# Moving later terms of an attention sum behind the next sum's first terms, and exponentials ahead of a negation, in a fused convolution and attention kernel

**Profiler page.** How to read it: one execution, slowest core, us unless ns; L and a number is a source line. 1 busy time by engine, 2 the same in 40 slices (tenths; PEclk the granted TensorE clock), 3 DMA queues, 4 the chain that set the end, 5 groups by cost and what they waited for, 6 DMA issues and landing times.

```text
span 1986.5 us, 34723 instructions
## 1 busy us (share of the span) xinstructions
PE 1846.8 (93%) x10715; PEld 1784.7 (90%) x10715; DVE 1713.3 (86%) x3155; ACT 1343.8 (68%) x3499; POOL 983.5 (50%) x1554
## 2 busy tenths in 40 slices
PE   7998888889999999999999999999999999999985
PEld 7988888888999899999999999999999999999975
DVE  5667777897888998999998888998988987899999
ACT  5676655556777667777777777767777767777653
POOL 3444454444555455455545555555455554554533
PEclk8999888899999999999999999999999999999988
DMA  7765554466666666666676667666666677666553
GB/s 220 201 190 136 163 140 115 129 165 180 169 183 179 178 172 184 176 186 187 183 187 179 184 175 187 185 185 184 186 179 185 176 209 184 174 170 169 146 141 90
DMA packets 86441, 343.18 MB, mean 173 GB/s; under 512 B 10410, under 2 KB 10484, under 8 KB 86260
## 3 DMA queue, kind: packets, MB, share of 16 engines
q1 hardware_dynamic: 49396, 238.19, 35.6%
q0 software_dynamic: 36864, 102.78, 28.0%
HBM read 219.03 MB, written 19.14 MB: 120 GB/s over the span
## 4 chain that ended last, share of the span: by engine, by line
PE 57%; DVE 31%; issue 5%; ACT 4%; POOL 2%; DMA 1%; DVEq 0%; ACTq 0%; SPq 0%; POOLq 0%
PE banks L575 53%; DVE hist_all L1059 13%; DVE banks L1059 7%; DVE end_terms L1019 2%; DVE mid_terms L1012 2%; DVE banks L992 2%; DVE mid_terms L1013 2%; PE banks L681 1%; DVE factors L1042 1%; PE banks L626 1%; ACT end_hi L870 1%; ACT end_lo L871 1%; POOL mid_lo L1198 1%; DMA hist_all<-in_x 1%; PE banks L669 1%
## 5 line engine op out<-in xcount | busy, mean ns | idle before, releaser
L1198 POOL TENSOR_TENSOR mid_lo<-mid_terms,mid_hi 128x392 fp32r<-128x392 f32 x512 | 545.5, 1082 | 288.3 <-DVE factors L1042 227.2
L575 PE MATMUL banks<-mid_hi,w_hi 128*128 128x378 f32 (+1 forms) x1536 | 561.3, 365 | 88.5 <-DVE hist_all L1059 64.8
L575 PE MATMUL banks<-end_hi,end_weight 128*128 128x378 f32 (+1 forms) x3072 | 604.3, 347 | 11.2 <-DVE banks L992 11.0
L575 PEld LDWEIGHTS banks<-end_hi,end_weight 128*128 128x128 f32 x3072 | 551.8, 194 | 16.6 <-issue 15.9
L1211 POOL DMA_DIRECT2D end_lo<-end_terms x256 | 227.6, 889 | 621.3 <-ACT end_lo L871 608.5
L575 PE MATMUL banks<-mid_lo,w_hi 128*128 128x378 f32 (+1 forms) x1536 | 525.4, 342 | 0.0
L575 PE MATMUL banks<-mid_hi,w_lo 128*128 128x378 f32 (+1 forms) x1536 | 524.8, 342 | 0.0
L575 PEld LDWEIGHTS banks<-mid_hi,w_hi 128*128 128x128 f32 x1536 | 294.9, 192 | 117.7 <-DVE hist_all L1059 87.5
L1059 DVE SCALAR_TENSOR_TENSOR hist_all<-hist_all,factors 128x784 f32<-128x784 f32 x368 | 387.6, 1053 | 3.6
L883 ACT ACTIVATE banks<-banks,conv_bias 128x784 f32<-128x784 f32 x217 | 192.3, 886 | 226.6 <-PE banks L575 226.1
L1059 DVE SCALAR_TENSOR_TENSOR banks<-hist_all,factors,banks 128x784 f32<-128x784 f32 x311 | 322.4, 1037 | 5.5
(11 more groups left out here) (91 smaller groups left out, 1727.8 us busy)
## 6 DMA issues: line engine op xcount, KB each, us to landing
end_weight<-end_weights SPq DMA_DIRECT2D x256, 768.0 KB, 4.2
end_lo<-end_terms POOLq DMA_DIRECT2D x256, 392.0 KB, 4.0
hist_all<-in_x SPq DMA_DIRECT2D x32, 392.0 KB, 5.0
out<-hist_all SPq DMA_DIRECT2D x32, 392.0 KB, 5.5
end_weights<-hist_all SPq DMA_DIRECT2D x8, 768.0 KB, 4.0
hist_all<-in_L_conv_conv_w SPq DMA_DIRECT2D x8, 576.0 KB, 4.6
hist_all<-in_L_conv_ih_w SPq DMA_DIRECT2D x1, 48.0 KB
hist_all<-in_L_conv_hh_w SPq DMA_DIRECT2D x1, 48.0 KB
```

Source lines behind the costliest of these rows:

```text
L575: mm = nc.tensor.matmul(bank[:, o0 * HALF:o1 * HALF], w[:, row, :], terms[:, (o0 + row - 1) * HALF:(o1 + row - 1) * HALF], start=fresh and ...
L1198: nc.gpsimd.tensor_tensor(mid_lo[t.n % 2][:, m, :], mid_terms[t.n % 2][:, m, :], mid_hi[t.n % 2][:, m, :].bitcast(f32), ALU.subtract).then ...
```

**Starting point.**

| | before |
|---|---|
| median of 3 runs | 1982.28 us (1979.91 to 1985.13) |
| the profiled execution: time, span | 1988.26 us, 1986.5 us |
| mean granted TensorE clock | 0.97 |
| TensorE matmuls busy | 1846.8 us (93%) |
| VectorE busy | 1713.3 us (86%) |
| ScalarE busy | 1343.8 us (68%) |
| GpSimd busy | 983.5 us (50%) |
| chain that ended last | PE 57%, DVE 31%, issue 5%, ACT 4%, POOL 2% |

**Computes.**

```python
for idx in range(L):                                     # L = 8
    x = relu(conv3x3(x, conv_w[idx]) + conv_b[idx])
    seq = x.mean((-2, -1))
    ht, ct = dsu(seq, ht, ct)                            # two small linear cells, tanh/sigmoid
    if idx != 0:
        hx, cx = ht[0], ct[0]                            # of image 0
        k = k * dsu(k, hx, cx)
        v = v * dsu(v.mean((-2, -1)), hx, cx)[..., None, None]
    # attention
    q = x.mean((-2, -1))
    w = softmax(q . k / sqrt(128))                       # over the idx earlier layers
    x = x + sum_u w[u] * v[u]                            # "the sum": idx terms of 128x784
    k, v = append(k, q), append(v, x)
```

**Change tried.** On VectorE, the tails of a sum beyond the first two run after the factors and first terms of the next task's sum, if that next task has tails of its own, and no sum of image 0 runs in the slot; the counting of semaphores is split for that, the tails getting one of their own. On ScalarE, the two instructions that round and negate the end terms are separated, and in slots without work of image 0 the exponentials stand between them.

```diff
+FIRST_TAILS = 2
...
+def count_links():
+
+    links = tails = 0
+    for t in ATTENDING:
+        t.links, t.tails = links, tails
+        links += 1 + (t.layer if t.leads or t.head == t.layer else t.head + 1)
+        tails += 0 if t.leads else max(0, t.layer - 1 - t.head)
...
             def round_end(t):
...
-                terms = end_terms[t.n % DEPTH][:, :, :]
-                nc.scalar.activation(end_hi[t.n % 2][:, :, :], terms, ACT.Copy)
-                nc.scalar.activation(end_lo[t.n % 2][:, :, :], terms, ACT.Copy, scale=-1.0).then_inc(end_rounded, 1)
+                nc.scalar.activation(end_hi[t.n % 2][:, :, :], end_terms[t.n % DEPTH][:, :, :], ACT.Copy)
+
+            def negate_end(t):
+
+                nc.scalar.activation(end_lo[t.n % 2][:, :, :], end_terms[t.n % DEPTH][:, :, :], ACT.Copy,
+                                     scale=-1.0).then_inc(end_rounded, 1)
...
                     round_end(cur)
                 if behind and behind.layer and slot > SCRATCH_FREE:
                     exponentials(behind)
+                if alone and cur is not None:
+                    negate_end(cur)
                 if lead:
                     own_relu("seq", lead)
                 if updates:
                     own_cells("upd", lead3)
                 if not alone and cur is not None:
                     round_end(cur)
+                    negate_end(cur)
...
                 for u in range(first, end):
-                    dve.wait_ge(link, t.links + 2 + u)
+                    if t.blends and u > t.head:
+                        dve.wait_ge(tail_link, t.tails + u - t.head)
+                    else:
+                        dve.wait_ge(link, t.links + 2 + u)
...
-                    ins.then_inc(link if u < l - 1 else attended, 1)
+                    if u == l - 1:
+                        ins.then_inc(attended, 1)
+                    elif t.blends and u >= t.head:
+                        ins.then_inc(tail_link, 1)
+                    else:
+                        ins.then_inc(link, 1)
...
                 if early:
                     maximum(behind)
+                tails = behind3.layer if behind3 else 0
+                if tails and attends and behind.head < behind.layer and not (lead4 and lead4.layer):
+                    tails = min(tails, behind3.head + FIRST_TAILS)
                 if behind3 and behind3.layer:
-                    attend(behind3, behind3.head + 1, behind3.layer)
+                    attend(behind3, behind3.head + 1, tails)
...
                 if attends:
                     make_factors(behind)
                     attend(behind, 0, behind.head)
+                if behind3 and tails < behind3.layer:
+                    attend(behind3, tails, behind3.layer)
                 if coming is not None and not coming.late:
                     form_middle(coming)
```

More of the change, by code:

```diff
@@ L106, in __init__ @@
         self.late = self.leads and layer > 0
-        self.number = self.attending = self.links = self.head = self.row = None
+        self.number = self.attending = self.links = self.tails = self.head = self.row = None
         self.row_before = self.pair_before = self.older = self.quad = self.scored = self.pooled = None
@@ L122 @@
 ATTENDING = sorted((t for t in TASKS if t.layer), key=lambda t: t.n + (1.5 if t.leads else 0))
-_links = 0
 for _k, _t in enumerate(ATTENDING):
-    _t.attending, _t.links = _k, _links
+    _t.attending = _k
     _t.pooled = sum(u.layer < L - 1 for u in ATTENDING[:_k + 1])
-    _links += _t.layer + 1
 LASTS = [t for t in ATTENDING if t.layer == L - 1]
@@ L188, in give_pairs @@
         pairs.append((t.n + (3 if t.blends else 2), t.pair, t))
+def count_links():
[4 more added lines that the diff above has]
+        tails += 0 if t.leads else max(0, t.layer - 1 - t.head)
 give_rows()
 give_heads()
+count_links()
 give_pairs()
@@ L350, in conv_seq_kernel @@
         link = sem("link")
+        tail_link = sem("tail_link")
         pooled_ready = sem("pooled_ready")
```

**After the run.** Slower: a run takes 1.5% more time than it did.

The changed kernel took 2014.43 us (median of four runs, 2007.34 to 2017.46) against 1981.43 us of the kernel before in the same comparison: a ratio of 1.0154, with a 95% interval of 1.0130 to 1.0177. It is 1.5% slower; the forecast was 1976 us, with 1995 us as its upper end.

What follows compares the result with a forecast made beforehand. The kernel was taken to alternate between two bounds: TensorE's work, and its stops for VectorE to move a sum's first terms. 1982.3 - 15 (tails) + 9 (late negation in quads) = 1976 us, range 1960 to 1995 us.

Steps and rivals of the forecast that it cites:

- stops at the start of a slot: TensorE at slot starts, waiting for VectorE to move a sum's first terms: 64.8 us in 79 waits, 0.8 us each.
- moving the later tails gives 15 us: TensorE's wait before its next convolution: 25 to 40 waits touched at 0.5 to 0.75 us, 12 to 30 us, taken as 15.
- the late negation costs 9 us: Quads' gates ahead of the scores: a quarter of some 50 quads tight, TensorE stopped about 0.7 us in each, 9 us.
- the price of 0.7 us for a tight quad: Scores behind a quad's gates: a shift of 0.84 us would stop TensorE for about 0.7 us.
- ScalarE's work would shift by up to 0.84 us, and GpSimd's DMA by about 2 us: Behind the exponentials' wait: negation of 0.84 us now runs after it; mostly unseen by TensorE, except in a quad's slot.
- every quad being as tight as the one seen: Quad slots: most tight, 50 times 0.7 us is 35 us, gain 15 us, time 2002 us; chance of slower overall 0.27.

**Why the prediction was wrong.**

**What made the kernel slower.** The change moves ScalarE's negation of the end terms behind the exponentials, for which ScalarE waits. In the 53 slots in which a quad's gates are computed (those of up to four tasks together), everything behind that wait then comes later: the tanh of the gates on ScalarE, and GpSimd's DMA of the end terms, which needs the negation and stands ahead of the gates in GpSimd's order. The gates, the updates of the state and the scores of the next slot follow one another, and the last update ended later by 1.0 us (5.54 to 6.54 us behind the start of the exponentials, medians). TensorE stops at the scores: its wait for the state rose from 6.9 to 38.0 us. With the late negation only in those 53 slots (and the tails moved) the kernel took 1.0161 times the time before, and with the negation early in just those slots it took 0.9982 times, against 1.0154 for the whole change. With the negation moved and all tails in their old place it took 1.0166 times, and with the tails moved and the negation in its old place 0.9953 times.

**That TensorE, on whose work the time mostly hangs, stops at the start of a slot until VectorE has moved a sum's first terms out of the banks: right.** This wait was 64.8 us before and 22.2 us after.

**That moving the later tails gives 15 us: right in kind, a bit high.** With the tails alone moved the ratio was 0.9953 (0.9933 to 0.9973), which is 9 us. Between 25 and 40 waits were to be touched; in the traces their number fell by 37 (79 to 42). The wait fell by 34.7 us (64.8 to 30.1), but 28.3 us of that came back, as waits for the seed that VectorE writes ahead of the end terms (11.0 to 27.9 us) and for the state (6.9 to 18.3 us). That fits VectorE's busy time, which was the same (1713.3 and 1712.0 us): a TensorE that starts sooner meets VectorE's seed and GpSimd's gates sooner. The prediction said that some would come back, and took it as small.

**That the late negation costs 9 us, since only a quarter of some 50 quads is as tight as the one seen: the step that failed.** The place was right, the quads' gates ahead of the scores, and so, nearly, was the price of 0.7 us for a tight quad. The count was wrong. With the tails moved, the late negation in the 53 quad slots costs 1.0161 - 0.9953 = 0.021, or 41 us on 1981 us; with the tails in their old place the late negation costs 33 us (1.0166). That is 0.6 to 0.8 us for each of the 53 quads, and not 0.7 us for a quarter of them. In the traces of the kernel before, the scores started within 0.3 us of the state's last update in 23 of 60 quad slots, and another 18 had 0.31 to 0.55 us; the update came 1.0 us later, which is more than either had to spare. An estimate from these rows: some 1.0 us in 23 slots and, as 0.15 us is the least distance seen, some 0.7 us in 18 make 36 us.

**That ScalarE's work would shift by up to 0.84 us, and GpSimd's DMA by about 2 us: right, but only the first was priced.** In the quad slot shown the issue began 0.97 us ahead of the exponentials before and 1.49 us behind them after, a shift of 2.46 us. With a wait added so that only the DMA comes late in the quad slots, and ScalarE's order untouched, the kernel took 1.0102 times the time before, against 0.9982 without that wait. GpSimd runs in order, and behind the DMA stand the gates, a rest of the middle terms, the updates of the state and the other rest. The prediction took a shift of 0.84 us at the gates from ScalarE alone. In 31 of the quad slots, those with tails, the last update came 1.04 us later in the changed kernel than in the one that has the negation early in the quad slots, and 0.81 us later with the late DMA alone.

**That every quad being as tight as the one seen would give 2002 us: the right rival, with too small a chance.** Its 35 us for the quads lie near the 33 to 41 us measured; its gain of 15 us was too high by 6 us. Together the sum came out 12 us below the 2014 us measured.

**VectorE's longer work explains little of it.** In the changed kernel VectorE was busy 26.9 us longer (1713.3 to 1740.2 us). Its two instructions that form the middle terms took 22.2 us more (324.0 to 346.2 us), as GpSimd's rests of these terms, now late, run beside them. The rows below are from the changed kernel, in which such instructions take 1.03 us on GpSimd and 0.56 us on VectorE as medians:

```profile
1232.33 0.55 DVE L1028 TENSOR_TENSOR mid_terms<-hist_all 128x392 f32<-128x392 f32 x1
1232.40 1.36 POOL L1227 TENSOR_TENSOR mid_lo<-mid_terms,mid_hi 128x392 fp32r<-128x392 f32 x1
...
1232.81 1.39 DVE L1029 TENSOR_TENSOR mid_terms<-hist_all 128x392 f32<-128x392 f32 x1
```

That looked like a rival cause. But with the negation late in the 147 slots without a quad only, VectorE was still busy 22.1 us longer than with the tails alone moved (1734.1 against 1712.0 us), and the ratio was 0.9982 against 0.9953, with intervals that overlap (0.9957 to 1.0007, and 0.9933 to 0.9973). In the quads' own slots such collisions weren't taken away by themselves; there, with the late negation in just these slots, TensorE's waits for VectorE (sum and seed) were 45.2 us, against 58.0 us with the tails alone. The Trainium skill, in "SBUF — State Buffer", section "Who interferes with whom", says that a VectorE instruction with two inputs in SBUF contends with a GpSimd instruction that reads SBUF, and that the one that comes second waits for the other. The rows above agree: GpSimd's instruction began inside VectorE's first one and took 0.33 us longer than usual, VectorE's second one began inside GpSimd's, took 1.39 us, and ended 0.44 us after it.

**What stays open.** How the loss divides between the late tanh and the late DMA isn't shown. The late DMA alone gives 0.012 of the 0.017, though its last update was late by 0.81 us and not by 1.04 us. With ScalarE's tanh alone delayed, by 0.51 and 0.62 us in 31 of the quad slots, the ratios were 1.0012 and 1.0003 against 0.9982; but the last update there came later by 0.15 and 0.34 us only, and no run has the tanh as late as in the changed kernel with the DMA in its old place.

The granted clock has a part as well. At the same clock of 0.975 the changed kernel's span was 2005.5 us (one run) and that with the tails alone 1974.9 to 1976.5 us (three runs), so that some 30 of the 40 us between these two kernels remain at equal clock; the other 10 us go with a lower clock, 0.967 to 0.975 in the four runs of the one and 0.974 to 0.981 in the ten of the other. Why the clock fell isn't shown. At 0.975 the kernel with the DMA alone late had a span of 2004.9 us (one run), as long as the changed kernel's, so that what it leaves of the 0.017 may be the clock's. And in the two profiled executions TensorE's idle time accounts for 18.4 of the 40.2 us between their spans (132.9 and 151.3 us); the other 21.8 us stand as busy time of TensorE (1842.6 and 1864.4 us), of which the clock's 0.975 against 0.969 makes some 11 us, an estimate (0.6% of 1843 us).

**What to carry to other kernels.**

Idle time ahead of an instruction can be room in which something useful is done for another engine: before moving work from one side of a wait to the other, look at who consumes that work and what stands behind it in the consumer's in-order queue, not only at the mover's own engine. Here the negation of 0.85 us was free where it stood, and its move cost 33 to 41 us: it let both a tanh on ScalarE and a DMA issue at the head of GpSimd's slot come late, and both stand ahead of the same scores. And when one tight case has been found in a trace, count in how many slots the slack is smaller than the shift before pricing it; here it was smaller in 41 of 60, of which 23 had none. A delay put in on purpose has to be measured where it ends, too: a tanh 0.62 us later left the last update only 0.34 us later.

**What the hardware showed that was not expected.**

An issue of a DMA from GpSimd stands in the trace as 0.85 to 1.04 us of that engine's time (256 issues of 392 KB, 883 ns in the middle), but the next GpSimd instruction began as early as 0.56 us after the issue had begun, 0.61 us in the quad slots shown. Moving that issue behind the gates in the quads' slots took the changed kernel from 1.0154 to 1.0694 times the time before. Small copies on ScalarE, by contrast, were cheaper than they looked: three of 128 columns, 249 ns each in the trace, delayed what followed by 0.51 us and not by 0.75 us, as their intervals in the trace overlap.
